# States (2,0), (2,1), (3,0), (4,0) of dA in SBUF, and dBx made between two scans

**Profile.** One profiled execution on the slowest core, in us unless ns is written; L12 is line 12 of the kernel. 1 busy time (PEld: TensorE's weight loads), 2 busy tenths in 40 slices (PEclk: granted clock), 3 DMA queues, 4 the chain that ended last, 5 costly groups with the idle time before them and its releaser, 6 DMA issues. The chain is left out here.

```text
span 866.8 us, 10417 instructions
## 1 busy us (share of the span) xinstructions
PE 612.2 (71%) x2977; PEld 461.0 (53%) x2977; DVE 773.8 (89%) x1172; ACT 537.6 (62%) x1170; POOL 487.0 (56%) x271
## 2 busy tenths in 40 slices
PE   2576768587867778587867678587867687756565
PEld 1253556465645556465645556465645565645443
DVE  6548999989999998989999998989999998999862
ACT  3657675755676665756676756756666756665362
POOL 3334575746476664746475664747475765655631
PEclk9898989786988879786989879786989878788585
DMA  3005413222031414123041414123040414141000
GB/s 76 1 24 184 141 62 132 71 97 106 24 136 43 160 50 151 57 99 109 25 148 35 159 50 155 52 99 103 29 147 28 151 50 153 51 152 49 6 13 12
DMA packets 30092, 73.45 MB, mean 85 GB/s; under 512 B 3323, under 2 KB 13660, under 8 KB 30044
## 3 DMA queue, kind: packets, MB, share of 16 engines
q1 hardware_dynamic: 29056, 72.53, 25.2%
q10 hardware_dynamic: 988, 0.43, 0.2%
HBM read 70.33 MB, written 2.62 MB: 84 GB/s over the span
## 5 line engine op out<-in xcount | busy, mean ns | idle before, releaser
L377 POOL TENSOR_TENSOR hC<-hs,BC 128x1024 f32<-128x1024 f32 x128 | 322.1, 2519 | 90.8 <-DVE hs L699 90.1
L699 DVE TENSOR_TENSOR_SCAN hs<-dA_ps,dBx 128x512 f32<-128x512 f32 x192 | 228.8, 1205 | 20.6 <-ACT dA_ps L457 17.8
L457 ACT ACTIVATE dA_ps<-dt,negA 128x255 f32<-128x255 f32 x384 | 166.4, 472 | 126.2 <-DVE hs L699 126.0
L868 PE MATMUL y_ps<-ident,hC 128*128 128x128 f32 x1024 | 148.1, 297 | 19.4 <-POOL hC L377 19.4
L681 DVE TENSOR_TENSOR dBx<-BC,dtx_ps 128x1024 f32<-128x1024 f32 x128 | 153.6, 1200 | 0.0
L868 PEld LDWEIGHTS y_ps<-ident,hC 128*128 128x128 f32 x1024 | 131.3, 154 | 27.1 <-POOL hC L377 21.4
L369 POOL TENSOR_TENSOR h_xn<-h,h_inv 128x1408 f32<-128x1408 f32 (+1 forms) x22 | 45.0, 2046 | 160.2 <-DVE h_inv L601 150.9
L699 DVE TENSOR_TENSOR_SCAN hs<-dA_sb,dBx 128x512 f32<-128x512 f32 x64 | 113.7, 1795 | 1.5
L909 PE MATMUL a_ps<-nT,inT 128*128 128x256 f32 x256 | 76.6, 465 | 0.0
L881 PE MATMUL f_ps<-wguT,xqT 128*128 128x352 f32 x68 | 36.0, 621 | 54.2 <-ACT xc L523 54.2
L909 PEld LDWEIGHTS a_ps<-nT,inT 128*128 128x128 f32 x256 | 64.2, 251 | 14.2
(11 more groups left out here) (146 smaller groups left out, 1211.9 us busy)
## 6 DMA issues: line engine op xcount, KB each, us to landing
BC<-bc_rows SPq DMA_DIRECT2D x64, 1024.0 KB, 6.7
fx<-in_L_attn_x_dram SPq DMA_DIRECT2D x16, 128.0 KB, 2.1
out_dram<-yo SPq DMA_DIRECT2D x16, 128.0 KB, 1.8
bc_rows<-bc SPq DMA_DIRECT2D x16, 32.0 KB, 1.5
in_raw<-in_L_attn_in_proj_w_dram ACTq DMA_DIRECT2D x1, 256.0 KB
sg<-in_L_ffn_w_down_dram SPq DMA_DIRECT2D x1, 176.0 KB, 3.2
sg<-in_L_ffn_w_gate_dram SPq DMA_DIRECT2D x2, 64.0 KB, 3.5
op_raw<-n_L_attn_out_proj_w_dram ACTq DMA_DIRECT2D x1, 128.0 KB
```

Source lines behind the costliest of these rows:

```text
L377: nc.gpsimd.tensor_tensor(hC[b][:], hs[b][:], C.unsqueeze(2).to_broadcast([P, CN, NH, L]), ALU.mult).then_inc(S["hC_ok"], 1)
L457: last = nc.scalar.activation(dst[:, hh, 1:L], dt[p][:, hh, 1:L], ACT.Exp, scale=negA[:, hh, s:s + 1])
L699: nc.vector.tensor_tensor_scan(hs[s][:, j].rearrange(flat), dA.rearrange(flat), dBx[c % 2][:, j].rearrange(flat), 0.0, ALU.mult, ALU.add). ...
L868: last = nc.tensor.matmul(y_ps[:, t, hh * P:(hh + 1) * P], hC[c % RING][:, j, hh, t * P:(t + 1) * P], ident[:], is_transpose=True, start=F ...
```

**Timings so far.**

| | before |
|---|---|
| time, median of 3 runs (lowest to highest) | 867.35 us (867.13 to 875.71) |
| the profiled execution: its own time, its span | 868.65 us, 866.8 us |
| mean granted TensorE clock | 0.83 |
| VectorE busy | 773.8 us, 89% |
| TensorE busy (matmul) | 612.2 us, 71% |
| ScalarE busy | 537.6 us, 62% |
| GpSimd busy | 487.0 us, 56% |
| scans of PSUM states (192) | 228.8 us, mean 1205 ns; idle before them 20.6 us |
| scans of SBUF states (64) | 113.7 us, mean 1795 ns; idle before them 1.5 us |
| dBx products (128) | 153.6 us, mean 1200 ns |
| hC products on GpSimd (128) | 322.1 us, mean 2519 ns |

**Reference program.**

```python
def fp4_linear(x, w):      # blocks of 16: scale = max|.|/6, round to the grid 0, .5, 1, 1.5, 2, 3, 4, 6
    return fp4_quant_dequant(x) @ fp4_quant_dequant(w).T

def ffn(x):                # 128 -> 352 -> 128
    return fp4_linear(silu(fp4_linear(x, w_gate)) * fp4_linear(x, w_up), w_down)

def mamba(x):              # D_INNER 256, 16 states per channel
    xi, z = split(x @ in_proj_w.T)
    xc = silu(depthwise_conv4(xi) + conv_b)
    dt_raw, B, C = split(xc @ x_proj_w.T)
    dt = softplus(dt_raw @ dt_proj_w.T + dt_proj_b)
    dA, dBx = exp(dt * A), dt * xc * B          # A = -exp(A_log)
    h[t] = dA[t] * h[t-1] + dBx[t]              # per channel and state
    return ((h . C) + xc * D) * silu(z) @ out_proj_w.T

x = x + 0.5 * ffn(layernorm(x))
x = x + mamba(layernorm(x))
x = x + 0.5 * ffn(layernorm(x))
```

**Change tried.** Four states of dA are still held in SBUF, but now (2,0), (2,1), (3,0) and (4,0), each a tile of its own with its own wait; the other twelve alternate between the two banks. VectorE makes dBx of the next chunk between the two scans of a chunk instead of behind them, and most of its other work has another place in the pass: both rounding steps of h and dBx of the next sequence's chunk 0 come ahead of scan (7,1), the product h = sg * up comes behind scan (4,1), the scales of h behind scan (5,1), the last rounding step of x behind scan (6,0), and dtx ahead of scan (7,0). On ScalarE dA of (5,0) and (5,1) are made ahead of the softplus chain. On GpSimd three products move by one or two chunks. Blank lines are left out.

```diff
@@ -40,8 +40,8 @@
     NC = NS // CN
     GC = 2
     NG = NC // GC
-    EARLY = (3, 4)
-    LATE = [c for c in range(NC) if c not in EARLY]
+    AHEAD_STATES = [(2, 0), (2, 1), (3, 0), (4, 0)]
+    BANK_STATES = [(c, j) for c in range(NC) for j in range(CN) if (c, j) not in AHEAD_STATES]
     RING = 4
     AHEAD = 5
     XB, HB = DM // QB, FI // QB
...
@@ -389,13 +389,13 @@
                         a, b = k.head
                         wait_past(pool, "x_trans", feeds(i - 2))
                         by_block(x_xn[:, a:b], f_n[:, a:b], x_inv[:, a:b], (b - a) * XB, "x_inv", feeds(i - 1), "x_norm")
-                    if c == 4 and k.body:
+                    if c == 6 and k.body:
                         a, b = k.body
                         wait_past(pool, "h_trans", feeds(i - 3) * NF)
                         by_block(h_xn[:, a:b], h[:, a:b], h_inv[:, a:b], (b - a) * HB, "h_inv", feeds(i - 2), "h_norm")
-                    if c == 6 and k.norm:
+                    if c == 7 and k.norm:
                         rstd(p_rstd, 0, TS, "p", norms(i))
-                    if c == 6 and k.head:
+                    if c == 7 and k.head:
                         a, b = k.head
                         by_block(x_xn[:, a:b], x_q[:, a:b], x_sc[:, a:b], (b - a) * XB, "x_round", feeds(i - 1), "x_quant")
                     if c == 7 and k.start:
@@ -453,27 +453,25 @@
             def dA_state(k, c, j, dst):
                 p, s = (k.par + c // NC) % 2, c % NC * CN + j
+                if (c % NC, j) == BANK_STATES[0]:
+                    act.wait_ge(S["dt_ok"], k.seq(c) + 1)
                 for hh in range(NH):
                     last = nc.scalar.activation(dst[:, hh, 1:L], dt[p][:, hh, 1:L], ACT.Exp, scale=negA[:, hh, s:s + 1])
                 return last
-            def dA_chunk(k, c):
+            def dA(k, c, j):
                 if k.has_chunk(c):
-                    if c % NC == 0:
-                        act.wait_ge(S["dt_ok"], k.seq(c) + 1)
-                    before = LATE[LATE.index(c % NC) - 1] + c // NC * NC - (NC if c % NC == 0 else 0)
-                    for j in range(CN):
-                        wait_past(act, "scan_ok", states(k.i, before, j))
-                        dA_state(k, c, j, dA_ps[j]).then_inc(S["dA_ok"], 1)
-            def dA_ahead(k, c):
+                    m = BANK_STATES.index((c % NC, j))
+                    c0, j0 = BANK_STATES[m - 2]
+                    wait_past(act, "scan_ok", states(k.i, c0 + c // NC * NC - (NC if m < 2 else 0), j0))
+                    dA_state(k, c, j, dA_ps[m % 2]).then_inc(S["dA_ok"], 1)
+            def dA_ahead(k, c, j):
                 if k.has_chunk(c):
-                    wait_past(act, "scan_ok", states(k.i, c - NC, CN - 1))
-                    for j in range(CN):
-                        last = dA_state(k, c, j, dA_sb[EARLY.index(c % NC)][:, j])
-                    last.then_inc(S["dA_early"], 1)
+                    wait_past(act, "scan_ok", states(k.i, c - NC, j))
+                    dA_state(k, c, j, dA_sb[AHEAD_STATES.index((c % NC, j))]).then_inc(S["dA_early"], 1)
             def normalize(dst, src, scale, shift, a, b, name, n):
                 act.wait_ge(S[name + "_shift"], n)
@@ -509,11 +507,14 @@
                     nc.scalar.copy(xqT[:, a * P:b * P], u_ps[:, a * P:b * P]).then_inc(S["x_evac"], 1)
                 if k.head:
                     normalize(f_n, fx[(n - 1) % RING], f_rstd, f_shift, *k.head, "f", feeds(i - 1))
-                dA_chunk(k, 1)
-                dA_ahead(k, EARLY[1])
-                dA_chunk(k, 2)
+                dA(k, 1, 0)
+                dA_ahead(k, 3, 0)
+                dA(k, 1, 1)
+                dA_ahead(k, 4, 0)
+                dA(k, 3, 1)
+                dA(k, 4, 1)
                 if k.prep:
                     act.wait_ge(S["z_ps"], pr)
                     nc.scalar.activation(zs[(n + 1) % RING][:].rearrange(flat), f_ps[:].rearrange(flat),
@@ -532,8 +533,10 @@
                     hidden_piece(k, 0)
+                dA(k, 5, 0)
                 if k.head:
                     magnitude(x_m[:, k.head[0]:k.head[1]], x_xn[:, k.head[0]:k.head[1]], "x", feeds(i - 1))
+                dA(k, 5, 1)
                 if k.prep:
                     act.wait_ge(S["bc_ps"], pr)
                     wait_past(act, "bc_out", 16 * (pr - 2))
@@ -553,7 +556,6 @@
                     last.then_inc(S["sp_relu"], 1)
                     act.wait_ge(S["sp_abs"], pr)
                     nc.scalar.activation(sp_exp[:], sp_abs[:], ACT.Exp, scale=-1.0).then_inc(S["sp_exp"], 1)
-                dA_chunk(k, 5)
                 if k.prep:
                     act.wait_ge(S["sp_exp"], pr)
@@ -564,19 +566,23 @@
                     act.wait_ge(S["y3_trans"], tails(i))
                     nc.scalar.copy(y3T[:].rearrange(flat), g_ps[:]).then_inc(S["y3_evac"], 1)
-                dA_chunk(k, 6)
+                dA(k, 6, 0)
+                dA(k, 6, 1)
                 if k.prep:
                     act.wait_ge(S["dt_sum"], pr)
                     nc.scalar.copy(dt[1 - par][:], a_ps[:]).then_inc(S["dt_ok"], 1)
-                dA_chunk(k, 7)
+                dA(k, 7, 0)
+                dA(k, 7, 1)
                 if k.body:
                     magnitude(h_m[:, a:b], h_xn[:, a:b], "h", feeds(i - 2))
                 if k.norm:
                     normalize(p_n, x1[(n + 2) % RING], p_rstd, p_shift, 0, TS, "p", norms(i))
-                dA_chunk(k, NC)
-                dA_ahead(k, NC + EARLY[0])
+                dA(k, NC, 0)
+                dA_ahead(k, NC + 2, 0)
+                dA(k, NC, 1)
+                dA_ahead(k, NC + 2, 1)
             run(act, iteration, {FIRST: plain, FIRST + 1: quantized})
@@ -591,7 +597,7 @@
                 nc.vector.memset(dA_ps[j][:, :, 0:1], 0.0).then_inc(S["zeros"], 1)
             nc.vector.memset(u_ps[:, TS * P:NT * P], 0.0).then_inc(S["zeros"], 1)
             for t in dA_sb:
-                nc.vector.memset(t[:, :, :, 0:1], 0.0).then_inc(S["zeros"], 1)
+                nc.vector.memset(t[:, :, 0:1], 0.0).then_inc(S["zeros"], 1)
             def scales(am, sc, inv, name, n):
                 dve.wait_ge(S[name + "_amax"], n)
@@ -687,12 +693,14 @@
                 if not k.has_chunk(c):
                     return
                 n, s = chunks(k.i, c), c % RING
-                if c in EARLY:
-                    dA = dA_sb[EARLY.index(c)][:, j]
-                    dve.wait_ge(S["dA_early"], k.i * len(EARLY) + EARLY.index(c) + 1)
+                if (c, j) in AHEAD_STATES:
+                    m = AHEAD_STATES.index((c, j))
+                    dA = dA_sb[m][:]
+                    dve.wait_ge(S["dA_early"], k.i * len(AHEAD_STATES) + m + 1)
                 else:
-                    dA = dA_ps[j][:]
-                    dve.wait_ge(S["dA_ok"], (k.i * len(LATE) + LATE.index(c)) * CN + j + 1)
+                    m = BANK_STATES.index((c, j))
+                    dA = dA_ps[m % 2][:]
+                    dve.wait_ge(S["dA_ok"], k.i * len(BANK_STATES) + m + 1)
                 if j == 0:
                     dve.wait_ge(S["dBx_ok"], n)
                     wait_past(dve, "hC_ok", n - RING)
@@ -713,53 +721,57 @@
                 scan_state(k, 0, 0)
+                dBx_chunk(k, 1)
                 scan_state(k, 0, 1)
                 if k.head:
                     block_max(x_am[:, a:b], f_n[:, a:b], "f_norm", "x_amax", F)
-                dBx_chunk(k, 1)
                 scan_state(k, 1, 0)
+                dBx_chunk(k, 2)
                 if k.head:
                     scales(x_am[:, a:b], x_sc[:, a:b], x_inv[:, a:b], "x", F)
                 scan_state(k, 1, 1)
-                dBx_chunk(k, 2)
+                scan_state(k, 2, 0)
+                dBx_chunk(k, 3)
                 if k.tail:
                     dve.wait_ge(S["y_acc"], chunks(i - 1, NC - 1))
                     nc.vector.tensor_tensor(y3[:].rearrange(flat), y_ps[:].rearrange(flat),
                                             zs[(n - 1) % RING][:].rearrange(flat), ALU.mult).then_inc(S["y3_ok"], 1)
-                scan_state(k, 2, 0)
                 scan_state(k, 2, 1)
-                dBx_chunk(k, 3)
                 scan_state(k, 3, 0)
+                dBx_chunk(k, 4)
                 scan_state(k, 3, 1)
-                dBx_chunk(k, 4)
                 scan_state(k, 4, 0)
+                dBx_chunk(k, 5)
+                scan_state(k, 4, 1)
                 if k.body:
                     dve.wait_ge(S["g_evac"], tiles_before(i - 2) + (bb - ba))
                     dve.wait_ge(S["u_evac"], tiles_before(i - 2) + (bb - ba))
                     nc.vector.tensor_tensor(h[:, ba:bb], sg[:, ba:bb], up[:, ba:bb], ALU.mult).then_inc(S["h_ready"], 1)
-                scan_state(k, 4, 1)
-                if k.body:
                     block_max(h_am[:, ba:bb], h[:, ba:bb], "h_ready", "h_amax", BF)
+                scan_state(k, 5, 0)
+                dBx_chunk(k, 6)
                 if k.head:
```

(47 more changed lines are left out.)

**Effect.** Run time went up by 1.9%.

The changed kernel takes 886.02 us (median of 4 runs, 883.56 to 886.57) against 867.36 us, a ratio of 1.0186 with the 95% interval [1.0122, 1.0249]. The ratio is that of the means, as one of the runs before took 875.71 us; that of the medians is 1.0215. The kernel is slower, clear of noise; whether by 2% stays open. The profiled execution took 886.1 us, its span is 884.3 us, and the mean granted TensorE clock is 0.809.

What follows compares the result with a forecast made beforehand. VectorE was taken as nearly full, with all losses on the path: gains of 3.1 and about 0.4 us against 5.7 lost, net +2.2 us per sequence, 15 times, 867.35 + 33 = 900 us, between 860 and 922.

Steps and rivals of the forecast that it cites:

- SBUF scans keep 0.7 of their 2.4 us: VectorE's SBUF scans, placed behind the scan that releases GpSimd: excess of 2.4 us per sequence falls to 0.7, for (2,1).
- The wait for dA of (5,0) goes, 1.4 us: VectorE's wait for dA of state (5,0) disappears, as ScalarE makes it earlier: 1.4 us gained per sequence.
- the last step of h gains 0.4: The last rounding step of h on VectorE gets about 0.4 us shorter per sequence.
- Between the last scan of a sequence and scan (1,0) VectorE loses 1.7 us to f_n and dA: ScalarE needs about 5.6 us there where VectorE has 4.2 us to do; with dA of (1,0), 1.7 us lost.
- The softplus chain still ends 20.6 us after scan (1,1), and VectorE idles 3.1 us: Ahead of sp_lost: chain no shorter, VectorE arrives some 17.5 us after scan (1,1), so 3.1 us idle per sequence.
- the other side: Strongest rival: the softplus chain shortens with ScalarE's order, the 3.1 us idle vanish, sum -0.9 x 15, 854 us.
- The last step of x stands in GpSimd's h_xn up to 1.8 us, 0.9 more than before: The last rounding step of x falls into GpSimd's 2.59 us product h_xn and waits: 0.9 us more per sequence.
- Net +2.2 us per sequence, 15 times: Sum of all terms per sequence, gains against 5.7 us of loss, over 15 sequences: 33 us slower.

Runs made afterwards that it cites:

- the part alone: Only the four SBUF states, alternating banks and dBx between the scans, against the kernel before: 889.54 us; with dBx back between the steps of h, 868.78 us.

**Why the prediction was wrong.**

The prediction was 900 us (860 to 922); the kernel took 886.0 us, 1.0186 times the time before by the means. By the medians 18.7 us were lost where 33 were forecast. The direction came out right by luck: the terms of the prediction, as measured, add up to a gain of 0.55 us per sequence (4.0 us gained, 3.5 lost), and what made the kernel slower are steps that the prediction put at nothing, above all the variance of p, 1.1 us in each sequence.

**The main cause of the measured outcome.** Shorter scans bought nothing by themselves, and the new order of VectorE's other work, which was to use the time won, put small steps where GpSimd or ScalarE holds VectorE up. Shown by runs: with the SBUF states and dBx between the scans alone, and all other work as before (dBx of the next sequence's first chunk too), the time was 868.8 against 868.7 us, though the SBUF scans took 30.6 us less; between scan (1,1) and scan (5,0) ScalarE and TensorE set the pace, as VectorE's waits for up and dA show, which rose by 47 us. With the full change and three steps moved, the time was 825.9 us: the last rounding step of x ahead of sp_lost is worth 34.9 us of it, the variance of p out of GpSimd's product 17.1, dA of (2,1) behind dA of (1,0) 8.4. So the whole reordering with good places would have made the kernel 4.9% faster, and three places cost 60 us of 886. These gains hold a part that is the clock's: three sequences of the changed kernel had a gate stage with a lowered clock and took 1.7 us more than the others, and with the step of x or the variance moved one and none were left. The rival, that GpSimd's held up products cost the time, fell: their mean, 2519 ns before, stayed between 2763 and 2804 ns in all seven kernels with the new states, of 826 to 890 us.

**Point by point.**

- *SBUF scans keep 0.7 of their 2.4 us, a gain of 1.7 us per sequence.* Measured (28.6 - 20.7) / 4 = 2.0 us. Right.
- *The wait for dA of (5,0) goes, 1.4 us; the last step of h gains 0.4.* Measured 5.9 / 4 = 1.5 and 0.55 us. Right; the waits for dA that are left, 1.6 / 4 us, are others, counted in the next point.
- *Between the last scan of a sequence and scan (1,0) VectorE loses 1.7 us to f_n and dA.* Measured (3.2 + 1.6) / 4 = 1.2 us with all bank waits in it, and 1.6 us in most sequences (0.29, 1.06 and 0.25). Right.
- *The softplus chain still ends 20.6 us after scan (1,1), and VectorE idles 3.1 us.* This is the step that failed: the idle time was 0.94 to 1.70 us, 5.9 / 4 = 1.5 on average. In three sequences of four VectorE came as early as forecast, 17.3 us after scan (1,1), but the chain was shorter, 18.9 us. In the fourth the chain took its 20.6 us, and VectorE came at 19.7: it had waited 0.7 us for up, and the product h took 3.19 instead of 1.59 us beside GpSimd's product. The timeline of two sequences after shows both. In each, the first row starts where scan (1,1) ends and the row of sp_lost where the chain has ended, 20.6 us later in one and 18.9 in the next; the row between them is the product h of the first:

```profile
429.23 1.29 DVE L707 TENSOR_TENSOR_SCAN hs<-dA_sb,dBx 128x512 f32<-128x512 f32 x1
...
441.20 3.19 DVE L754 TENSOR_TENSOR h<-sg,up 128x1408 f32<-128x1408 f32 x1 [0.72 <-ACT up L487]
...
449.82 0.69 DVE L764 SCALAR_TENSOR_TENSOR sp_lost<-a_ps,sp_exp 128x512 f32<-128x512 f32 x1 [0.94 <-ACT a_ps L563]
...
479.87 1.29 DVE L707 TENSOR_TENSOR_SCAN hs<-dA_sb,dBx 128x512 f32<-128x512 f32 x1
...
498.77 0.69 DVE L764 SCALAR_TENSOR_TENSOR sp_lost<-a_ps,sp_exp 128x512 f32<-128x512 f32 x1 [1.64 <-ACT a_ps L563]
```

- What shortened it goes with TensorE's granted clock in the gate tiles. VectorE reached scan (1,1) sooner (10.1 us after the end of scan (7,1), where it took 12.0), ScalarE made xc sooner, and TensorE, which in the four sequences of the trip had waited 3.5 to 4.7 us for xc, waited 1.4 to 2.8 us. The first gate tiles behind such a wait, before and then twice after (start, us, idle before):

```profile
367.68 1.51 PE L881 MATMUL f_ps<-wguT,xqT 128*128 128x352 f32 x2 [3.70 <-ACT xc L523]
```

```profile
335.13 0.83 PE L889 MATMUL f_ps<-wguT,xqT 128*128 128x352 f32 x2 [2.77 <-ACT xc L524]
...
433.00 1.32 PE L889 MATMUL f_ps<-wguT,xqT 128*128 128x352 f32 x2 [1.97 <-ACT xc L524]
```

- The gate stage before in two sequences, with granted clocks of 0.64 and 0.78 (a mix of the levels 1.2 and 2.4 GHz), and after in one of the sequences of 48.9 us, with 1.00, and in the one whose chain took 20.6 us, with 0.78 (columns: stretch, us, busy of PE, PEld, DVE, ACT, POOL, then PEclk, DMA share, GB/s):

```profile
367.50:376.00 8.50, 8.32 (x28) 5.89 (x29) 8.43 (x6) 2.35 (x7) 4.71 (x2) 0.64 0.00 0
...
464.90:472.60 7.70, 7.45 (x32) 5.35 (x33) 7.63 (x6) 2.58 (x8) 4.72 (x2) 0.78 0.00 0
```

```profile
383.80:390.00 6.20, 5.93 (x33) 4.64 (x34) 6.20 (x6) 2.77 (x8) 4.86 (x2) 1.00 0.00 0
...
432.70:440.60 7.90, 7.60 (x33) 5.45 (x34) 7.78 (x7) 2.78 (x8) 6.36 (x3) 0.78 0.00 0
```

- The stage took 6.2 us at the full clock, where it took 7.7 to 8.5 before, and 7.9 in the one sequence in which the clock still fell; the difference of 1.7 us is that between the chains of 18.9 and 20.6 us. The Trainium skill (TensorE: Matmul & The Clock Gate, the part on the HAM clock gate) says that the throttled state is the default and that activity releases it. The trace agrees in part: in four stages read before, the clock was 0.64 to 0.79 behind waits of 3.5 to 4.6 us, and in the trip after it was 1.00 behind three of the four shorter ones. But it fell behind one of 1.97 us and held behind one of 2.77, so the length of this wait alone doesn't decide it, and what does stays open. No run took the clock apart from the order that brings it; that it shortened the chain is read from the trace and not tested.
- The prediction had named the other side: with a shorter chain the idle time is gone, and the sum is 854 us. Half of the idle time did go, not by ScalarE's order but by a quicker gate stage, and the kernel came to 886 and not near 854 us because of the terms below.
- *The last step of x stands in GpSimd's h_xn up to 1.8 us, 0.9 more than before.* Measured 2.59 - 0.65 = 1.9 us, and 0.8 more. Right, and the costliest place of the change.
- *Not in the sum:* the variance of p stood in hC in each sequence, 1.1 us, the product h in one of four, 0.4 us on average, and 0.6 us on average at the loop's return. On the other side the waits for up and g_ps fell by 0.5 us. Without these terms the trip would have been quicker than before.
- *Net +2.2 us per sequence, 15 times.* The terms were read from sequences of 46.7 us and the count from a mean of 46.9, while half of the loop's sequences took 50.3 to 50.8 before: there the last step of x already stood 2.1 us (2.82 us instead of 0.7). The loop went from 48.6 to 49.5 us per sequence, +0.9. Of the 17.5 us of span the 15 sequences that were counted make 11.4 (714.6 against 703.3 us from the first dtx to the last); 4.7 us lie before the first dtx and 1.4 behind the last, where the prediction had nothing.

The Trainium skill (SBUF — State Buffer, Who interferes with whom) states that VectorE and GpSimd take a shared pair of ports by an exclusive lock for a whole instruction, that a VectorE instruction with two SBUF inputs meets it, and that tensor_scalar can take it in a two-port mode. The traces show the waiting: SBUF scans and the steps of x and h wait for the end of the product that runs, PSUM scans stay at 1.2 us, and the 128x2 variance takes 1.26 us inside a product and 0.16 outside; in which mode it ran they do not show. It goes the other way too: a product that starts just behind an SBUF scan took 3.20 instead of 2.35 us. The kernel of 825.9 us had products as slow, so no cost of that was seen.

**What to carry to other kernels.**

Before a wait inside an instruction is removed, ask which engine sets the length of that stretch: here 30 us of quicker scans bought nothing (868.8 against 868.7 us) until VectorE's other work was moved in. When work is moved, check each step with two SBUF inputs, and small tensor_scalar steps too, against what GpSimd runs then, and prefer a place in front of a wait for another engine: one step of 0.69 us in each sequence was worth 34.9 us of the whole by its place. Read the periods of several passes before taking terms from one: a mean can mix passes of 46.7 and 50.8 us.

**What the runs showed that was not expected.**

- A tensor_scalar over 128x2 numbers took 1.26 us beside a running GpSimd product and 0.16 us elsewhere; moving it made the kernel 17.1 us faster.
- The gains of three moves, each tried alone, added up to 60 us, and the three at once gained as much.
- An earlier restart of TensorE (1.4 to 2.8 instead of 3.5 to 4.7 us of idle time ahead of the gate tiles) went, in three sequences of four, with a granted clock of 1.00 instead of 0.64 to 0.79 there, and with a softplus chain 1.7 us shorter than in the fourth. The mean over the whole span fell all the same, from 0.83 to 0.81, so the mean does not tell what a stage got.
- Moving one dBx of 1.2 us from between two steps of h to ahead of both made the part alone slower by 20.8 us, as the second step then stood in GpSimd's product for 1.1 us longer in each of the twelve full sequences. With the short sequences that step accounts for 17 us, and what made up the other 4 us wasn't tried.
